# The first expert layer on its picked tokens alone, with one-hot products to gather and scatter them

### Which function is being tuned?

```python
def _L0_ffn_ref(x, gate_w, w1, w2):
    EXPERT_CAPACITY = 2.0
    B, T, C = x.shape
    E = gate_w.shape[1]
    cap = int(EXPERT_CAPACITY * T / E)                      # 14 tokens
    scores = jnp.einsum('BTC,CE->BTE', x, gate_w)
    probs = jax.nn.softmax(scores, axis=-1)
    probs_et = jnp.transpose(probs, (0, 2, 1))
    top_p, top_idx = jax.lax.top_k(probs_et, cap)
    xin = jnp.take_along_axis(x[:, None, :, :], top_idx[..., None], axis=2)
    h = jax.nn.gelu(jnp.einsum('BElC,ECH->BElH', xin, w1), approximate=False)
    y = jnp.einsum('BElH,EHC->BElC', h, w2)
    y = y * top_p[..., None]
    b_idx = jnp.arange(B)[:, None, None]
    out = jnp.zeros((B, T, C), x.dtype).at[b_idx, top_idx].add(y)
    return out

x = x + attn0(norm(x)); x = x + xattn0(norm(x), ctx, bias); x = x + _L0_ffn_ref(norm(x), ...)
x = x + attn1(norm(x)); x = x + xattn1(norm(x), ctx);       x = x + _L1_ffn_ref(norm(x), ...)
```

### What does the change do?

The first expert layer gets functions of its own. VectorE makes, from the picked tokens' running count, one-hot matrices; TensorE gathers 8 x 14 tokens of each batch with them, and every expert then works on its 16 x 14 = 224 tokens (read as 256 columns). A whole expert is one step: one gelu, one high part, one low part of 128x896. The outputs stay in `y_all`; at the end TensorE transposes them and adds them at their tokens with a matrix that holds the gates, which comes by way of DRAM. TensorE computes the hidden product of expert e + 1 before the output product of expert e. Weights have four buffers, and the first four experts' weights are loaded and split during the cross attention. The second expert layer keeps its form; its semaphores are now shared with the first, with other counts.

```diff
...
+SLOTS = E * CAP
+PICKS = B * CAP
+WBUF = 4
...
+        hl_taken = [0]
+        sw1_hl, sw2_hl = ([[halved(128, FF) for h in range(2)] for i in range(WBUF)] for w in range(2))
+        xg_hl = [halved(128, E * PICKS) for h in range(2)]
+        sh_hl = [[halved(128, NF * PICKS + 32) for h in range(2)] for i in range(3)]
+        prob0_flat = prob[0][:, :, :].rearrange("p j n -> p (j n)")
+        sw1 = w1 + [prob0_flat[:, 2048 + i * FF:2048 + (i + 1) * FF] for i in range(2)]
+        sw2 = w2 + [prob0_flat[:, 3072 + i * FF:3072 + (i + 1) * FF].rearrange("p (g d) -> p g d", g=NF)
+                    for i in range(2)]
+        shid = [prob0_flat[:, 4096 + i * NF * PICKS:4096 + (i + 1) * NF * PICKS] for i in range(2)]
...
+        tok_rows = carve(S, B * D).rearrange("p (b d) -> p b d", b=B)
+        onehot = carve(S, B * SLOTS).rearrange("p (b e r) -> p b e r", b=B, e=E)
+        y_all = carve(128, B * SLOTS).rearrange("p (b e r) -> p b e r", b=B, e=E)
+        y_rows = carve(SLOTS, B * D).rearrange("p (b d) -> p b d", b=B)
+        scatter, slot_re, gate_re = (carve(SLOTS, NTOK) for i in range(3))
+        mask_T, slot = (carve(S, 128) for i in range(2))
+        slot_T = carve(128, S)
+        iota = inv_area[:, 1024:1024 + SLOTS].rearrange("p (e r) -> p e r", e=E)
+        iota_row = inv_area[0:1, 1024:1024 + SLOTS]
+        tri = [inv_area[0:S, at:at + S] for at in (1024 + SLOTS, 1024 + SLOTS + S)]
+        slot_col = inv_area[0:SLOTS, 1024 + SLOTS + 2 * S:1025 + SLOTS + 2 * S]
...
+            sparse_constants(dve, chain)
...
+        def picked_at(e):
+
+            first = min(e * PICKS, E * PICKS - 256)
+            return first, e * PICKS - first
+
+        def sparse_tensor(pe, n):
+            m = sf
             pe.wait_ge(xn_ready, 2 * n + 2)
-            if l == 0:
-                pe.wait_ge(ld_ffn, 16 * FFN_LOADS)
+            pe.wait_ge(ld_ffn, 16 * FFN_LOADS)
             for b in range(B):
-                mm = nc.tensor.matmul(PS[0:S, 6, b * ng:(b + 1) * ng], XN[:, b * S:(b + 1) * S],
-                                      gate_w[l][:, 0:ng], start=True, stop=True)
+                mm = nc.tensor.matmul(PS[0:S, 6, b * E:(b + 1) * E], XN[:, b * S:(b + 1) * S],
+                                      gate_w[0][:, 0:E], start=True, stop=True)
+            nc.tensor.matmul(PS[0:SLOTS, 6, 500:501], iota_row, ones[0:1, 0:1], start=True, stop=True)\
+                .then_inc(m["logit"], 1)
+            for b in range(B):
+                mm = nc.tensor.transpose(PS[0:S, b // 4, (b % 4) * 128:(b % 4 + 1) * 128],
+                                         XN[:, b * S:(b + 1) * S], ident[:, :])
+                if b % 4 == 3:
+                    mm.then_inc(m["bank"], 1)
+            hold_clock(2)
+            pe.wait_ge(m["gates"], 1)
+            nc.tensor.transpose(PS[:, 5, 0:S], routed, ident[0:S, 0:S]).then_inc(m["gtr"], 1)
+            hold_clock(3)
+            pe.wait_ge(m["picked"], 1)
+            nc.tensor.transpose(PS[0:S, 4, 64:192], work[:, 0:S], ident[:, :]).then_inc(m["slots"], 1)
+            pe.wait_ge(m["mtc"], 1)
+            nc.tensor.matmul(PS[0:S, 4, 192:320], tri[1], mask_T, start=True, stop=True).then_inc(m["slots"], 1)
+            hold_clock(1)
+            for i in range(4):
+                pe.wait_ge(m["bankc"], i + 1)
+                pe.wait_ge(m["hot"], i + 1)
+                for j in range(4):
+                    b = 4 * i + j
+                    mm = nc.tensor.matmul(PS[:, i, j * SLOTS:(j + 1) * SLOTS], tok_rows[:, b, :],
+                                          onehot[:, b, :, :].rearrange("p e r -> p (e r)"), start=True, stop=True)
+                mm.then_inc(m["bank"], 1)
+            nc.tensor.transpose(PS[:, 5, 320:320 + S], slot, ident[0:S, 0:S]).then_inc(m["slots"], 1)
+
+            def three_passes(dst, a_hl, b_hl, first, last):
+                nc.tensor.matmul(dst, a_hl[0], b_hl[0], start=first, stop=False)
+                nc.tensor.matmul(dst, a_hl[0], b_hl[1], start=False, stop=False)
+                return nc.tensor.matmul(dst, a_hl[1], b_hl[0], start=False, stop=last)
+
+            def hidden_product(e):
+                pe.wait_ge(m["w1sp"], e + 1)
+                if e == 0:
+                    pe.wait_ge(m["bankc"], 8)
+                    pe.wait_ge(m["xlo"], 4)
+                if e >= 2:
+                    pe.wait_ge(m["hact"], e - 1)
+                first, off = picked_at(e)
+                for f in range(NF):
+                    mm = three_passes(PS[:, 2 * (e % 2) + f // 2, (f % 2) * 256:(f % 2 + 1) * 256],
+                                      [w[:, f * 128:(f + 1) * 128] for w in sw1_hl[e % WBUF]],
+                                      [x[:, first:first + 256] for x in xg_hl], True, True)
+                mm.then_inc(m["h"], 1)
+
+            def output_product(e):
+                pe.wait_ge(m["w2sp"], e + 1)
+                pe.wait_ge(m["hlo"], e + 1)
+                if e == 1:
+                    pe.wait_ge(m["slc"], 1)
+                if e >= 2:
+                    pe.wait_ge(m["yc"], e - 1)
+                for f in range(NF):
+                    mm = three_passes(PS[:, 4 + e % 2, 0:256],
+                                      [w[:, f * 128:(f + 1) * 128] for w in sw2_hl[e % WBUF]],
+                                      [x[:, f * PICKS:f * PICKS + 256] for x in sh_hl[e % 3]], f == 0, f == NF - 1)
+                mm.then_inc(m["y"], 1)
+
+            hidden_product(0)
+            for e in range(E):
+                if e + 1 < E:
+                    hidden_product(e + 1)
+                output_product(e)
+            pe.wait_ge(m["yc"], E)
+            for b in range(B):
+                mm = nc.tensor.transpose(PS[0:SLOTS, b // 4, (b % 4) * 128:(b % 4 + 1) * 128],
+                                         y_all[:, b, :, :].rearrange("p e r -> p (e r)"), ident[:, :])
+                if b % 4 == 3:
+                    mm.then_inc(m["bank"], 1)
+            pe.wait_ge(m["scat"], 1)
+            for b in range(B):
+                if b % 4 == 0:
+                    if b // 4 % 2:
+                        pe.wait_ge(m["ytcd"], b // 8 + 1)
+                    else:
+                        pe.wait_ge(m["bankc"], 8 + b // 8 + 1)
+                mm = nc.tensor.matmul(PS[:, 6 + b // HB, (b % HB) * S:(b % HB + 1) * S], y_rows[:, b, :],
+                                      scatter[:, b * S:(b + 1) * S], start=True, stop=True)
+                if b % HB == HB - 1:
+                    mm.then_inc(m["out"], 1)
+
+        def sparse_gpsimd(pool):
+            m = sf
+
+            def halve(hl, x, signal):
+                nc.gpsimd.tensor_tensor(hl[0], x, ones[:, 0:1].broadcast_to([128, FF]), ALU.mult)\
+                    .then_inc(pool_step, 1)
+                pool_count[0] = pool_count[0] + 1
+                pool.wait_ge(pool_step, pool_count[0])
+                nc.gpsimd.tensor_tensor(hl[1], x, hl[0].bitcast(fp32), ALU.subtract).then_inc(signal, 1)
+
+            pool.wait_ge(xa0["scores"], UNITS * B)
+            for e in range(E):
+                i = e % WBUF
+                pool.wait_ge(ld_sw[i], 32 * (e // WBUF + 1))
+                if e >= WBUF:
+                    pool.wait_ge(m["h"], e - WBUF + 1)
+                halve(sw1_hl[i], sw1[i], m["w1sp"])
+                if e >= WBUF:
+                    pool.wait_ge(m["y"], e - WBUF + 1)
+                halve(sw2_hl[i], sw2[i].rearrange("p g d -> p (g d)"), m["w2sp"])
+
+        def sparse_weights(sp, e):
+            i = e % WBUF
+            if e >= WBUF:
+                sp.wait_ge(sf["w2sp"], e - WBUF + 1)
+            elif e < 2:
+                sp.wait_ge(xa0["kspl"], B)
+                sp.wait_ge(xa0["vspl"], 3 * B)
+            else:
+                sp.wait_ge(xa0["tr"], 2 * NC * (B - 1) + 2 * NC)
+            sp.dma_start(sw1[i], t["L0_ffn_w1"][e:e + 1, :, :].rearrange("a c f -> (a c) f")).then_inc(ld_sw[i], 16)
+            sp.dma_start(sw2[i], t["L0_ffn_w2"][e:e + 1, :, :].rearrange("a (g p) d -> (a p) g d", p=128))\
+                .then_inc(ld_sw[i], 16)
+
+        def sparse_sync(sp):
+            m = sf
+            sp.wait_ge(m["wbe"], 1)
+            sp.dma_start(gates_kept[0], w_be).then_inc(m["kept"], 16)
+            sp.wait_ge(m["slc"], 1)
+            sp.dma_start(slot_kept, slot_T).then_inc(m["kept"], 16)
+            sp.wait_ge(m["kept"], 32)
+            for dst, kept in ((gate_re, gates_kept[0]), (slot_re, slot_kept)):
+                for e in range(E):
+                    sp.dma_start(dst[e * CAP:(e + 1) * CAP, :],
+                                 kept[e * B:(e + 1) * B, :].rearrange("(a b) s -> a (b s)", a=1)
+                                 .broadcast_to([CAP, NTOK])).then_inc(ld_re, 16)
+            sp.wait_ge(m["scat"], 1)
+
+        def sparse_scalar(act):
+            m = sf
+            act.wait_ge(m["gsub"], 1)
+            nc.scalar.activation(gate[:, :, 0:E], gate[:, :, 0:E], ACT.Exp).then_inc(m["gexp"], 1)
```

(176 more changed lines are left out.)

122 lines of the change are left out of this document (53 added, 69 removed).

### Where does the old version spend its time?

One profiled execution on the slowest core, in us unless ns is written; L12 is line 12 of the kernel. 1 busy time (PEld: TensorE's weight loads), 2 busy tenths in 40 slices (PEclk: granted clock), 3 DMA queues, 4 the chain that ended last, 5 costly groups with the idle time before them and its releaser, 6 DMA issues.

```text
span 1521.2 us, 25506 instructions
## 1 busy us (share of the span) xinstructions
PE 1426.3 (94%) x9258; PEld 1057.2 (69%) x9258; DVE 1087.2 (71%) x2089; ACT 898.9 (59%) x1879; POOL 804.3 (53%) x440
## 2 busy tenths in 40 slices
PE   7889999999999999999999977799999999997898
PEld 4547888888888888888668644455556555553587
DVE  5538887888878888888269674677777777780587
ACT  3427666666667766666257533366666666654475
POOL 4136444444444444431046182198888888898363
PEclk9999999999999999999999998899999999997899
DMA  3032222222222222210223120454635445220221
GB/s 80 27 110 54 53 54 54 53 54 54 54 54 54 54 53 54 54 32 15 87 66 114 42 63 21 112 133 97 147 84 133 112 105 140 62 62 1 81 85 56
DMA packets 72363, 107.23 MB, mean 70 GB/s; under 512 B 14430, under 2 KB 54694, under 8 KB 72110
## 3 DMA queue, kind: packets, MB, share of 16 engines
q1 hardware_dynamic: 59326, 90.53, 24.0%
q10 hardware_dynamic: 12912, 15.08, 3.3%
HBM read 66.52 MB, written 2.08 MB: 45 GB/s over the span
## 4 chain that ended last, share of the span: by engine, by line
PE 84%; DVE 8%; issue 2%; ACT 2%; POOL 2%; DMA 1%; SPq 1%; ACTq 0%; POOLq 0%; DVEq 0%
PE PS L637 9%; PE PS L1014 7%; PE PS L651 6%; PE PS L625 5%; PE PS L1028 5%; PE PS L994 5%; PE PS L626 5%; PE PS L627 5%; PE PS L653 5%; PE PS L652 5%; PE PS L1331 4%; PE PS L1333 3%; PE PS L1332 3%; PE PS L959 3%; PE PS L965 3%
## 5 line engine op out<-in xcount | busy, mean ns | idle before, releaser
L1117 POOL TENSOR_TENSOR QO_area<-QO_area,prob_a 125x896 f32<-125x896 f32 x160 | 336.0, 2100 | 27.8 <-ACT prob_a L1202 6.4
L796 ACT ACTIVATE HL<-PS 125x512 fp32r<-125x512 f32 (+1 forms) x384 | 206.6, 539 | 178.6 <-PE PS L637 159.4
L880 DVE TENSOR_TENSOR HL<-PS,HL 125x512 fp32r<-125x512 f32 (+1 forms) x384 | 237.8, 622 | 75.9 <-ACT HL L796 56.1
L1266 DVE TENSOR_REDUCE QO_area<-PS 112x1 f32<-112x500 f32 x384 | 238.6, 670 | 66.3 <-PE PS L994 66.3
L1202 ACT ACTIVATE prob_a<-PS 125x448 f32<-125x448 f32 x384 | 187.6, 540 | 108.4 <-PE PS L1014 105.4
L710 POOL TENSOR_TENSOR HL<-ctx_area,ones 125x512 fp32r<-125x512 f32 (+1 forms) x64 | 93.1, 1454 | 247.1 <-PE PS L653 195.5
L651 PE MATMUL PS<-HL 125*128 125x512 f32 (+1 forms) x384 | 155.6, 405 | 3.6 <-DVE HL L880 3.3
L625 PE MATMUL PS<-HL 128*128 128x500 f32 x336 | 152.9, 455 | 5.6 <-POOL HL L713 5.6
L1014 PEld LDWEIGHTS PS<-HL 98*125 98x125 f32 x768 | 103.9, 188 | 72.0 <-ACT prob_a L1202 38.2
L806 ACT ACTIVATE prob_a<-prob_a,neg_max 128x500 f32<-128x500 f32 x192 | 135.5, 706 | 29.7 <-DVE neg_max L872 28.4
L994 PE MATMUL PS<-HL 96*112 96x500 f32 x384 | 129.6, 414 | 22.9 <-DVE QO_area L1266 12.3
(11 more groups left out here) (200 smaller groups left out, 2995.1 us busy)
## 6 DMA issues: line engine op xcount, KB each, us to landing
HL<-prob_b SPq DMA_DIRECT2D x128, 187.5 KB, 4.0
ctx_area<-in_ctx_T SPq DMA_DIRECT2D x16, 750.0 KB, 13.1
ctx_area<-in_ctx SPq DMA_DIRECT2D x16, 750.0 KB
HL<-ctx_area SPq DMA_DIRECT2D x64, 187.5 KB, 3.8
QO_area<-gates_kept ACTq DMA_DIRECT2D x16, 448.0 KB, 3.7
inv_area<-in_ctx_T SPq DMA_DIRECT2D x8, 750.0 KB, 4.5
prob_a<-in_ctx_T SPq DMA_DIRECT2D x8, 750.0 KB, 4.3
inv_area<-inv_kept ACTq DMA_DIRECT2D x16, 256.0 KB, 3.4
```

The source lines that it names most:

```text
L880: nc.vector.tensor_tensor(pL[k % 3][0:KC, 0:width(g)], PS[0:KC, 2 + k % 3, 0:width(g)], pH[k % 3][0:KC, 0:width(g)].bitcast(fp32), ALU.sub ...
L1117: nc.gpsimd.tensor_tensor(late_acc[b % 2], before, late_p[n % LATE_P], ALU.add).then_inc(m["padd"], 1)
L1266: nc.vector.tensor_reduce(late_part[b % 2][:, u // NKB, u % NKB:u % NKB + 1], PS[0:2 * S, u % NKB, 0:KB], AX, ALU.max).then_inc(m["mx"], 1)
```

### How fast was the old version?

| what | value |
|---|---|
| time, median of 3 runs (lowest, highest) | 1523.01 us (1521.43, 1523.82) |
| the profiled execution, its time and span | 1522.98 us, 1521.2 us |
| busy share of the span: TensorE, VectorE, ScalarE, GpSimd | 94%, 71%, 59%, 53% |
| granted TensorE clock, mean of the span | 0.973 |
| first expert stage: norm before it ends, split of `XN` starts | 774.15 us |
| its first product starts; its gates are turned by TensorE | 776.90 us; 780.69 us |
| the next norm starts on TensorE | 862.72 us |
| share of the chain that ended last: TensorE, VectorE | 84%, 8% |

### What was predicted before the run?

The prediction took TensorE to bound the first expert stage; start, middle and tail, 17 + 35 + 7 = 59 us instead of 88.6, save 29 us, giving 1494 us, range 1485 to 1507 us.

### Faster or slower?

Run time went down by 2.4%.

The kernel after took 1485.09 us (median of four runs, 1482.98 to 1488.36), the kernel before 1522.22 us beside it. The ratio is 0.9762, with a 95% interval of 0.9741 to 0.9782: faster by 2.4%, about 37 us. The profiled execution took 1488.36 us, its span is 1486.6 us against 1521.2 us.

What follows compares the result with a forecast made beforehand.

Steps and rivals of the forecast that it cites:

- The old stage is bound by TensorE, one matmul per 0.203 us.: First expert stage before the change: 384 TensorE matmuls fill most of 88.6 us, and nothing else stands on the path.
- The start, 17 us: From the norm to gathered tokens: gates turned 6 us, picking 3, count 2, one-hots and gathering 6; 3 us passed before.
- The tail, 7 us: End of the first expert stage: transposes, copies, scattering products and the sum take about 7 us.
- The middle, 35 us: Gathered tokens to last expert output: 35 us, with 24 matmuls per expert at 0.17 us each, about 4 us.
- GpSimd's limit: Expert weights: 6.4 us each on GpSimd; the last four take 25.7 us after the first hidden product.
- The stages after it keep their pace.: Stages behind the first expert stage: claimed to take as long as before the change.
- The feared way to a slower kernel: Expert stage at half clock: 8 us per expert, 20 us for small matmuls and gates; stage 95, kernel 1530; slower 0.03.

### Why was the prediction right in its time and in part wrong in its steps?

**Where the time came from.** The kernel went from about 1522 to 1485 us; 1494 us was forecast, with a range of 1485 to 1507. It lies inside the range by 0.1 us, and two of the four executions lay below it: that part is luck. The main cause of the gain is the smaller expert stage, in which TensorE, ScalarE and VectorE all have fewer tokens to handle: from the norm in front of it to the next norm it took 66.5 us instead of 96.7. With TensorE's matmuls halved alone, and ScalarE and VectorE left at all 896 tokens, the stage lost only 9.2 us, because VectorE was then busy for 56.2 us of the 60 from 790 us on. With TensorE, ScalarE and VectorE at half the tokens and no gathering it lost 25.8 us. The change goes to a quarter of the tokens, pays for gathering and scattering, and loses 30.2 us.

**"The old stage is bound by TensorE, one matmul per 0.203 us."** Right as a reading (over the long run of the trace they are 0.207 us apart), but incomplete: with half of these matmuls left out and nothing else changed, the gain was 9.2 us of stage and 9 us of kernel.

**The start, 17 us from the norm's end to the gathered tokens.** It took 15.7 us, from 773.5 to 789.2 us. The gates were turned after 5.8 us (6 forecast), and one-hots and gathering, with gathering products of 3.8 us, took 5.9 us (6 forecast).

**The tail, 7 us.** It took 6.8 us, 825.1 to 831.9 us: 2.1 us of transposes, 3.5 us of scattering products, and the copies and the sum.

**The middle, 35 us.** It took 35.9 us, but of other parts than forecast, so the agreement is luck. This is the step that failed. The prediction had a matmul of 256 columns at 0.17 us and so 4 us per expert on TensorE; at full clock they came 0.12 us apart, 2.9 us per expert, and an expert took 3.17 us once GpSimd was relieved. The 0.17 us was a quarter of the 0.67 us of a burst of four, and a burst holds the way through the array once. An estimate from the trace after: its bursts have 0.19, 0.12 and 0.12 us between the first four starts and a last record of 0.28 us, together 0.71 us, at a pace of 0.12 us.

What made up for the cheaper matmuls were two costs that the sum did not hold. The first 24 products and the last 12 ran at the lower clock, 0.213 us apart, which is 36 x 0.093 = 3.4 us more. And GpSimd's splitting of the last weights held the last experts back: with that splitting cut to an eighth the stage took 60.8 us, 5.7 us less, of which about 1 us is the last product's clock. With TensorE's products computed twice the stage took 15.1 us more and not the 23 us that the added ones take, which shows the gaps. The prediction had seen GpSimd's limit, at 25.7 us after the first hidden product, and put it under TensorE's. It came at 27.4 us (792.3 to 819.7 us), 2.9 us of them a wait for the first output product. TensorE's 192 matmuls are 23 us at full clock, so GpSimd's limit lies over TensorE's, and the 5.7 us above show it.

The Trainium skill, page "TensorE: Matmul & The Clock Gate", section "Back-to-back issue gap", gives N/1.2 ns as the gap of an isolated matmul of N columns at the lower clock, 213 ns here, and the trace agrees with 0.213 us. At full clock it gives N/2.4 + 2.5 ns, 109 ns, where the trace has 0.12 us in these float32r passes with a weight load each, and the measurement decides.

**"The stages after it keep their pace."** Wrong by 4 us in the profiled runs, which is most of why 29 us were forecast and the profiled kernel gained 34.6. The self attention behind the stage took 56.2 us instead of 60.2. Before, TensorE had 2.2 us of idle time at the end of the stage, and the next norm began at a granted clock of 0.63 (1.2 GHz for most of the stretch), four matmuls in 2.60 us. After, the scattering products run up to the norm and these matmuls take 1.77 us. With three idle-filling matmuls put into the kernel before they took 1.77 us as well and the block 58.4 us: 1.8 us of the 4.0 us are shown to come from there. The other 2.2 us are no steady gain of the change: with less splitting on GpSimd, or with the products computed twice, the changed kernel runs the same program in this block and took 58.4 and 57.9 us, with a granted clock of 0.91 and 0.90 in its last third where it was 1.00 in the kernel after.

**The feared way to a slower kernel**, half the clock for all expert products, came true for 36 of the 192 matmuls: the first 24, 5.3 us, and the last 12, 2.8 us.

**What stays open.** The four buffers' own share is not measured: with two of them the kernel took 1515 us, but 14.8 us of that was a wait for the gates' transfer, which the smaller buffers had pushed back in the sync engine's program. Why TensorE's clock fell in the next block of some kernels only is open too. Each stage length is from one profile per kernel, so how much the stage itself varies from run to run is not measured. The medians of the kernels lie 37.1 us apart and the two profiled spans 34.6 us; the profiled execution of the kernel after was the slowest of its four, so 2.5 us of the gain lie in no stretch that is told here.

### What carries over to other kernels?

When work is left out, price the stage for each engine, not only for the one that fills it: here the busiest engine's 39 us were worth 9 us until the next engine had less to do too. After such a cut the engine that does the same work whatever the number of tokens (here GpSimd with the weights) can set the pace. Starting it ahead is part of the gain, here an estimated 8 us at most. When a buffer count changes, follow every instruction that stands behind its waits in the same engine's program; a small transfer behind a late load cost 14.8 us.

### What did the runs show of the hardware that was not expected?

GpSimd and VectorE slow each other down. Timeline of both in the kernel after: a subtraction on GpSimd while VectorE was idle, then two meetings with VectorE's subtractions:

```profile
750.33 1.27 POOL L1456 TENSOR_TENSOR HL<-prob_a,HL 128x512 fp32r<-128x512 f32 x1
...
797.53 1.04 POOL L1452 TENSOR_TENSOR HL<-ctx_area,ones 128x512 fp32r<-128x512 f32 x1 [2.85 <-PE PS L1396]
797.79 1.73 DVE L1602 TENSOR_TENSOR HL<-prob_a,HL 128x896 fp32r<-128x896 f32 x1
...
801.64 1.08 DVE L1602 TENSOR_TENSOR HL<-prob_a,HL 128x896 fp32r<-128x896 f32 x1
801.75 2.12 POOL L1456 TENSOR_TENSOR HL<-ctx_area,HL 128x512 fp32r<-128x512 f32 x1
```

GpSimd's subtraction took 1.3 us alone and 2.1 us beside VectorE, and VectorE's took 1.7 instead of 1.08 us in some experts. In these meetings the instruction that began first kept its own time (GpSimd's 1.04 us at 797.53, VectorE's 1.08 us at 801.64), and the one that began second was longer by most of the overlap. The Trainium skill, page "GPSIMD Engine Reference", section "1. Specifications", says that GpSimd shares its SBUF interfaces with VectorE and that instructions of VectorE with two SBUF inputs contend for them; the trace agrees. So the splittings ahead of the stage are cheap for a second reason: one expert's take 4.6 us there (2 x (1.04 + 1.27)), and 6.2 us beside VectorE (2 x (1.04 + 2.08)).

The runs of one kernel differ more than the stage's parts do: the kernel before took from 1514.96 to 1524.27 us in the 23 runs beside the last experiments, and the norm in front of the expert stage began between 765.2 and 768.8 us in the four profiles that run the program of the kernel before up to there, and between 762.2 and 765.4 us in three that run that of the kernel after. A difference of 2 us is therefore read from a stretch of the trace and not from the time of the kernel, and even there with care: the same program took 56.2 to 58.4 us for the block behind the stage.
